# Channel maxima from magnitudes and channel scales from two powers, in the expert stage of a decoder layer

### What is the reference?

```python
def smooth_quant_linear(x, w):              # x [512, C], w [O, C]
    amax_x = max(abs(x), axis=0)            # per channel, over the tokens
    amax_w = max(abs(w), axis=0)
    s = sqrt(maximum(amax_x, EPS) / maximum(amax_w, EPS))
    s = maximum(s, EPS)
    xs = x / s
    ws = w * s
    x_scale = maximum(max(abs(xs), axis=-1), EPS) / 127
    w_scale = maximum(max(abs(ws), axis=-1), EPS) / 127
    x_q = clip(round(xs / x_scale), -127, 127)
    w_q = clip(round(ws / w_scale), -127, 127)
    return x_q @ w_q.T * x_scale * w_scale.T

h = smooth_quant_linear(xe, guw)
gate, up = split(h, 2, axis=-1)
out = smooth_quant_linear(silu(gate) * up, dw)
```

### Which lines change?

ScalarE writes the magnitudes of the tokens to a free tile (Abs). VectorE takes the maximum of the first two token tiles and the last two, and then of the two halves, in place of one reduction with absolute values. The floor on the scale moves ahead of the square root (its square is applied to the ratio), and GpSimd forms both the root and its reciprocal, as powers 0.5 and -0.5, in place of a reciprocal on VectorE. In the attention sections ScalarE's Abs of the first linear stands behind the last work of section t = 3, and that of the second behind the exponentials of section t = 2.

```diff
@@ -452,6 +452,12 @@
                 return w_raw[:, :, D // 2:D]
             return (scaled_x, scaled_w)[i][:, :, 0:CHANNELS[which]]
+        def magnitudes(e, which):
+
+            if which:
+                return (w_raw if e == B - 1 else scaled_w)[:, :, D // 2:D]
+            return scaled_w[:, :, :]
+
         ring = [ctx.enter_context(nc.psum_tensor(f"ring{i}", [P, 512], F32)) for i in range(RING)]
         s_ps = ctx.enter_context(nc.psum_tensor("s_ps", [P, 2, 512], F32))
         n_ps = ctx.enter_context(nc.psum_tensor("n_ps", [P, 2, 512], F32))
@@ -494,13 +500,14 @@
         std_ready = sem("std_ready")
         normed = sem("normed")
         ew_loaded = sems("ew_loaded")
+        x_abs_ready = sems("x_abs_ready")
+        x_half_ready = sems("x_half_ready")
         x_top_ready = sems("x_top_ready")
         columns_loaded = [sem(f"columns_loaded{j}") for j in range(len(COLUMNS))]
         columns_done = sem("columns_done")
         floored = sem("floored")
         small_done = sem("small_done")
         ratio_ready = sems("ratio_ready")
-        root_ready = sems("root_ready")
         s_ready = sems("s_ready")
         x_scaled = sems("x_scaled")
         w_scaled = sems("w_scaled")
@@ -809,7 +816,8 @@
             def roots(e, which):
                 kc = CHANNELS[which] // P
                 pool.wait_ge(ratio_ready[which], e + 1)
-                power(tiny[:, 2, 0:kc], tiny[:, 1, 0:kc], 0).then_inc(root_ready[which], 1)
+                power(tiny[:, 2, 0:kc], tiny[:, 1, 0:kc], 0).then_inc(s_ready[which], 1)
+                power(tiny[:, 3, 0:kc], tiny[:, 1, 0:kc], 1).then_inc(s_ready[which], 1)
             def expert_deviation(e):
                 pool.wait_ge(e_var_ready, e + 1)
@@ -964,6 +972,21 @@
                     act.wait_ge(filled[k_out], done)
                 act.activation(att_hi[:, :, :], ring[k][:, :].rearrange("p (g t) -> p g t", g=KT), ACT.Copy)\
                     .then_inc(att_hi_ready, 1)
+
+            def magnitude(e, which):
+                if which == 0:
+                    act.wait_ge(normed, e * TT + TT)
+                    if e == 0:
+                        act.wait_ge(columns_done, len(COLUMNS))
+                    else:
+                        act.wait_ge(q_ready[1], 2 * e * TT)
+                else:
+                    act.wait_ge(act_ready, e + 1)
+                    if e == B - 1:
+                        for i_h in range(2):
+                            act.wait_ge(h_ready[i_h], 2 * 2 * FT)
+                act.activation(magnitudes(e, which), expert_tokens(e, 0, which)[:, :, 0:CHANNELS[which]],
+                               ACT.Abs).then_inc(x_abs_ready[which], 1)
             def channel_rows(e, which):
                 C = CHANNELS[which]
@@ -1146,6 +1169,8 @@
                         silu(b - 1)
                     if more:
                         exponential(*following(b, t))
+                    if expert and t == 2:
+                        magnitude(b - 1, 1)
                     if expert and t == 3 and more:
                         quantised(b - 1, 1, 1)
                     if more:
@@ -1161,6 +1186,8 @@
                         x_high(0, 1)
                     if more:
                         q_out(*following(b, t))
+                if b < B - 1:
+                    magnitude(b, 0)
                 if expert and b < B - 1:
                     expert_normalise(b - 1)
             up_high(1)
@@ -1176,6 +1203,7 @@
             def beside(b, f, late):
                 if (b, f, late) == (0, 0, 0):
+                    magnitude(B - 1, 0)
                     scales_row(B - 2, 1)
                     transposed_out(B - 2, 1, 1)
                 if (b, f, late) == (0, 2, 1):
@@ -1196,6 +1224,8 @@
                     silu(B - 1)
                     act.wait_ge(b2_loaded, 16)
                     act.activation(b2_hi[:, :], b2_raw, ACT.Copy).then_inc(b2_hi_ready, 1)
+                if (b, f, late) == (2, 0, 0):
+                    magnitude(B - 1, 1)
                 if (b, f, late) == (2, 2, 0):
                     channel_rows(B - 1, 1)
                 if (b, f, late) == (2, 3, 0):
@@ -1379,13 +1409,16 @@
             def channel_top(e, which):
                 C = CHANNELS[which]
-                if which == 0:
-                    dve.wait_ge(normed, e * TT + TT)
+                level = magnitudes(e, which)
+                dve.wait_ge(x_abs_ready[which], e + 1)
                 if (e, which) == (B - 1, 1):
                     for i_h in range(2):
                         dve.wait_ge(h_ready[i_h], 2 * 2 * FT)
-                dve.tensor_reduce(top[:, 0:C], expert_tokens(e, 0, which)[:, :, 0:C].rearrange("p t c -> p c t"),
-                                  AX.X, ALU.max, apply_absolute_value=True).then_inc(x_top_ready[which], 1)
+                dve.tensor_tensor(level[:, 0:2, :], level[:, 0:2, :], level[:, 2:4, :], ALU.max)\
+                    .then_inc(x_half_ready[which], 1)
+                dve.wait_ge(x_half_ready[which], e + 1)
+                dve.tensor_tensor(top[:, 0:C], level[:, 0, :], level[:, 1, :], ALU.max)\
+                    .then_inc(x_top_ready[which], 1)
             def channel_ratio(e, which):
@@ -1397,16 +1430,11 @@
                                   AX.X, ALU.max).then_inc(drained[k], 1)
                 dve.wait_ge(drained[k], done)
                 dve.wait_ge(floored, 2)
-                dve.scalar_tensor_tensor(tiny[:, 1, 0:kc], amax[:, 0:kc], Q_EPS,
-                                         inv_top_w[:, e, first:first + kc], ALU.max, ALU.mult)\
+                link = linked(e, which, 0)
+                link(dve.scalar_tensor_tensor(tiny[:, 0, 0:kc], amax[:, 0:kc], Q_EPS,
+                                              inv_top_w[:, e, first:first + kc], ALU.max, ALU.mult))
+                dve.tensor_scalar(tiny[:, 1, 0:kc], tiny[:, 0, 0:kc], Q_EPS * Q_EPS, None, ALU.max)\
                     .then_inc(ratio_ready[which], 1)
-
-            def channel_scale(e, which):
-                kc = CHANNELS[which] // P
-                link = linked(e, which, 0)
-                dve.wait_ge(root_ready[which], e + 1)
-                link(dve.tensor_scalar(tiny[:, 2, 0:kc], tiny[:, 2, 0:kc], Q_EPS, None, ALU.max))
-                dve.reciprocal(tiny[:, 3, 0:kc], tiny[:, 2, 0:kc]).then_inc(s_ready[which], 1)
             def scale_tokens(e, which):
                 C = CHANNELS[which]
@@ -1644,8 +1672,6 @@
                     channel_ratio(b - 1, 0)
                 features(*following(b, t), 0)
                 features(*following(b, t), 1)
-                if expert and t == 0:
-                    channel_scale(b - 1, 0)
                 add_residual(b, t)
                 if t == TT - 1:
                     variance(b)
@@ -1653,7 +1679,6 @@
                     x_low(0, 1)
                 if expert and t == 2:
                     channel_ratio(b - 1, 1)
-                    channel_scale(b - 1, 1)
                 if expert and t == 3:
                     linear_out(b - 1, 1)
                 mask_state(*following(b, t), 0)
@@ -1703,7 +1728,6 @@
                     expert_variance(B - 2)
                     channel_ratio(B - 1, 0)
                 if (b, f, late) == (0, 2, 0):
-                    channel_scale(B - 1, 0)
                     expert_shift(B - 2)
                 if (b, f, late) == (0, 3, 1):
                     scale_tokens(B - 1, 0)
@@ -1725,8 +1749,6 @@
                     channel_top(B - 1, 1)
                 if (b, f, late) == (2, 1, 0):
                     channel_ratio(B - 1, 1)
-                if (b, f, late) == (2, 1, 1):
-                    channel_scale(B - 1, 1)
                 if (b, f, late) == (2, 2, 1):
                     scale_tokens(B - 1, 1)
                     row_scale(B - 1, 1, 0)
@@ -1876,7 +1898,7 @@
                 C = CHANNELS[which]
                 for i, item in enumerate((RS, SS)):
                     k, free, _ = expert_slot(e, which, item)
-                    pe.wait_ge(s_ready[which], e + 1)
+                    pe.wait_ge(s_ready[which], 2 * e + 2 - i)
                     need(pe, drained[k], free)
                     for c in range(C // P):
                         last = pe.transpose(ring[k][:, bass.ts(c, P)],
```

### Where does the old version spend its time?

How to read it: one execution, slowest core, us unless ns; L and a number is a source line. 1 busy time by engine, 2 the same in 40 slices (tenths; PEclk the granted TensorE clock), 3 DMA queues, 4 the chain that set the end, 5 groups by cost and what they waited for, 6 DMA issues and landing times.

```text
span 1053.3 us, 13235 instructions
## 1 busy us (share of the span) xinstructions
PE 973.0 (92%) x4864; PEld 782.2 (74%) x4864; DVE 726.4 (69%) x1057; ACT 415.1 (39%) x654; POOL 439.6 (42%) x288
## 2 busy tenths in 40 slices
PE   4799989889998999789999999999999999999995
PEld 3677767667766777578787788888777788788884
DVE  4655785878586867859657767575787767676655
ACT  4432245534543463444524333334234433233320
POOL 2233322252235215544436454365446535455540
PEclk9999999999998999989999999999999999999998
DMA  9422100121013020523122223223222412223201
GB/s 329 146 75 90 50 31 12 60 82 40 11 51 130 21 76 6 215 78 132 59 86 78 102 88 132 99 75 130 80 76 85 163 60 76 76 75 115 75 13 40
DMA packets 44494, 89.99 MB, mean 85 GB/s; under 512 B 3088, under 2 KB 14224, under 8 KB 44432
## 3 DMA queue, kind: packets, MB, share of 16 engines
q1 hardware_dynamic: 35888, 84.44, 23.0%
q10 hardware_dynamic: 8544, 4.73, 1.5%
HBM read 79.72 MB, written 9.44 MB: 85 GB/s over the span
## 4 chain that ended last, share of the span: by engine, by line
PE 57%; DVE 12%; issue 12%; POOL 10%; ACT 6%; DMA 2%; SPq 1%; POOLq 0%; ACTq 0%; DVEq 0%
PE ring L221 7%; PE ring L223 7%; PE ring L222 7%; PE s_ps L221 6%; PE s_ps L223 6%; PE s_ps L222 6%; PE s_ps L1958 4%; POOL scaled_x L770 2%; POOL hid L786 2%; PE s_ps L1826 2%; PE ring L1916 1%; POOL xT_lo L740 1%; PE ring L1797 1%; DVE swish L1549 1%; PE n_ps L221 1%
## 5 line engine op out<-in xcount | busy, mean ns | idle before, releaser
L774 POOL TENSOR_TENSOR up_lo<-up_raw,up_hi 128x1280 fp32r<-128x1280 f32 x44 | 132.3, 3007 | 92.4 <-ACT up_hi L1023 92.4
L1089 ACT ACTIVATE swish<-s_ps 128x512 f32<-128x512 f32 x88 | 51.9, 589 | 241.9 <-PE s_ps L1958 241.2
L786 POOL TENSOR_TENSOR hid<-hid 128x512 f32<-128x512 f32 x44 | 57.5, 1307 | 208.7 <-DVE hid L1555 208.7
L221 PE MATMUL ring<-w_hi,xT_hi 128*128 128x512 f32 x256 | 103.4, 404 | 11.8 <-DVE w_lo L1242 11.8
L1549 DVE TENSOR_TENSOR swish<-swish,weightT_odd 128x512 f32<-128x512 f32 x44 | 53.3, 1211 | 84.2 <-ACT swish L1089 84.2
L222 PE MATMUL ring<-w_hi,xT_lo 128*128 128x512 f32 x256 | 102.6, 401 | 0.0
L1549 DVE TENSOR_TENSOR swish<-swish,weightT_even 128x512 f32<-128x512 f32 x44 | 51.7, 1175 | 73.4 <-ACT swish L1089 73.0
L223 PE MATMUL ring<-w_lo,xT_hi 128*128 128x512 f32 x256 | 102.2, 399 | 0.0
L779 POOL TENSOR_TENSOR down_lo<-down_raw,down_hi 128x640 fp32r<-128x640 f32 x44 | 80.3, 1825 | 6.7 <-ACT down_hi L1032 6.7
L740 POOL TENSOR_TENSOR xT_lo<-xT_raw,xT_hi 128x512 fp32r<-128x512 f32 x16 | 20.6, 1290 | 146.1 <-ACT xT_hi L901 141.2
L754 POOL TENSOR_TENSOR rot_b<-qk,ropes 128x512 f32<-128x512 f32 x32 | 41.6, 1300 | 79.3 <-ACT qk L920 79.3
(11 more groups left out here) (264 smaller groups left out, 2495.5 us busy)
## 6 DMA issues: line engine op xcount, KB each, us to landing
up_raw<-in_stream_up SPq DMA_DIRECT2D x44, 640.0 KB, 4.3
down_raw<-in_stream_down SPq DMA_DIRECT2D x44, 320.0 KB, 2.9
x_tok<-in_x SPq DMA_DIRECT2D x4, 1024.0 KB, 5.8
w_raw<-in_w SPq DMA_DIRECT2D x4, 1024.0 KB, 5.3
scaled_w<-in_w1T SPq DMA_DIRECT2D x4, 1024.0 KB, 5.4
x_scratch<-scaled_x SPq DMA_DIRECT2D x8, 512.0 KB, 4.3
xT_raw<-in_xT ACTq DMA_DIRECT2D x14, 256.0 KB, 2.7
x_even<-x_scratch SPq DMA_DIRECT2D x3, 1024.0 KB, 7.8
```

The lines of the kernel that those rows point to most:

```text
L221: pe.matmul(out, lhs_hi, rhs_hi, start=start, stop=False)
L774: pool.tensor_tensor(up_lo[:, n % 2, :], up_raw[:, n % 2, :], up_hi[:, n % 2, :].bitcast(F32), ALU.subtract).then_inc(up_lo_ready, 1)
L786: pool.tensor_tensor(hid[:, 2, :], hid[:, 0, :], hid[:, 1, :], ALU.add).then_inc(sum_ready, 1)
L1089: act.activation(swish[:, choice, :], h_ps[0][:, :], ACT.Silu).then_inc(swish_ready, 1)
```

### How long did it take before?

| what | value |
|---|---|
| time, median of 3 (lowest to highest) | 1055.17 us (1053.6 to 1055.49) |
| the profiled execution's own time | 1055.14 us |
| span of its trace | 1053.3 us |
| TensorE busy, share of the span | 973.0 us, 92% |
| VectorE busy | 726.4 us, 69% |
| ScalarE busy | 415.1 us, 39% |
| GpSimd busy | 439.6 us, 42% |
| granted TensorE clock, mean | 0.982 |

### What was predicted before the run?

TensorE, busy 92% of the span, was taken to bound the kernel through its waits for VectorE or ScalarE. Losses of 6.6, 0.9 and 1.5 us, less 1.2 and 1.5 us, made 6.3 us slower: 1061.5 us, between 1055.5 and 1066.5 us.

### Did it help?

Slower: a run takes 1.4% more time than it did.

The changed kernel took 1070.17 us, the median of four runs (1069.83 to 1072.11), against 1054.38 us for the kernel before in the same series. The ratio is 1.0139, with a 95% interval of 1.0124 to 1.0155: 15.8 us slower by the medians. The profiled execution took 1070.04 us, and its trace spans 1068.2 us.

The account below looks back on a forecast made before the run.

Parts of the forecast that it names:

- The late maxima and features: Second linear, experts 0 to 2: Abs behind the exponentials delays the maxima, so the next features come some 2.6 us later.
- The clock: TensorE behind its waits: the prediction named no change of its clock and gave no time for one.
- The sum: Losses and gains added: 7.8 us slower, or 6.3 us after 1.5 us from VectorE's freed time; 6.6 us from three experts.
- The size of a wait: Second linear, experts 0 to 2: features 2.6 us later, less 0.4 us from GpSimd's powers, taken as 2.2 us each.
- 0.4 us from the powers: Second linear: powers on GpSimd give back 0.4 us, as VectorE no longer waits 0.8 us ahead of the next state.
- The first linear: Section t = 0: Abs and maxima end 0.3 us later, 0.9 us in three; the earlier scale gives back 1.2 us.
- The start of the feed-forward stage: Abs delays the copy that TensorE already awaits for 3.4 us: about 1.5 us lost.
- What is given back: VectorE's freed time may return 1.5 us of the 7.8 us loss, leaving 6.3 us.
- The rival forecast: Scaling steps after each expert's scale shorten by 2 to 3 us, outweighing late maxima: 1052 us; faster by over 0.2%: 0.14.

### Why was the prediction wrong?

The forecast was 1061.5 us, between 1055.5 and 1066.5 us, slower. The kernel became slower, at 1070.17 us, and the place of the loss was named; its size was not. The main cause is that ScalarE's Abs of the second linear stands behind the exponentials and makes the channel maxima late, three times; TensorE stands still for them, and its clock then drops to half. With these three reductions alone put back on VectorE, and all else of the change kept, the kernel took 1054.53 us, against 1054.4 to 1055.7 us for the kernel before.

- **The late maxima and features: right.** It was forecast that the next tile's features start 2.6 us later, since they stand behind the maxima in VectorE's order. Counted from the statistics of the tile before, they started at 24.23 us before (185.16 less 160.93) and at 26.81 us after (185.49 less 158.68): 2.58 us.
- **The clock: the step that failed.** The sum had 2.2 us for each expert and nothing for TensorE's clock behind the wait. TensorE stood for 3.13 us and, with only two transposes between, for 1.23 us more. Its granted clock then was 0.50 to 0.52 of full speed for some 7 us, the 1.2 GHz level, and matmuls took 0.63 instead of 0.40 us. In the other two batch rows the clock had fallen by the end of the first wait, of 3.13 and 2.23 us: the two transposes right behind it took 0.69 and 0.66 us instead of 0.44 us. In the Trainium skill, "TensorE: Matmul & The Clock Gate", section "HAM oscillation — how this bites in real kernels", it is told that a wait between bursts of matmuls, there for a DMA, lets the clock fall, so that the next burst starts slow. This trace agrees, with a wait for VectorE: 0.63 us for a matmul behind it. With 13 matmuls of no use put into each of the three waits, and the maxima just as late, the clock stayed at 1.00 behind them, the three stretches behind took 3.11, 3.51 and 3.15 us less, and the kernel took 1062.01 us. So about 8 of the 15.8 us lost came back by the clock alone; a part of it, in the last batch row, is not the wait's, since that stretch ran at a clock of 0.84 even with the three reductions put back, against 0.74 with the change. That the remaining loss is close to the forecast is partly luck, as the points below show: the waits were longer than forecast, and more was given back.
- **A price that was there to be read.** What the clock costs could have been taken from the kernel before: behind its wait of 4.58 us for the state, TensorE's next 16 matmuls took 2.03 us at a clock of 0.50, and 16 such matmuls behind a wait of 0.82 us took 1.12 us at 1.00.
- **The size of a wait: too small.** The forecast had 2.6 us for it less 0.4 us from the powers. The stretch from the statistics of token tile t = 1 to those of t = 2 grew by 3.65, 3.65 and 2.53 us. The features took 2.36 us for two in the first two cases, against 1.28 us before, since their new time falls on GpSimd's `xT_lo`, which started 0.09 us ahead of them; that is 1.08 us twice. In the third no `xT_lo` runs there, they took 1.29 us, and the growth of 2.53 us is near the forecast 2.6 us. With the features moved ahead of the maxima, away from `xT_lo`, none of them took over 0.70 us. The 0.4 us from the powers came: with the three reductions put back and the powers kept, the stretch behind was 0.53 and 0.55 us shorter than before in the first two cases. In the Trainium skill, "SBUF — State Buffer", section "SBUF: two separate sides", VectorE, in an instruction with two SBUF inputs, and a GpSimd instruction that reads SBUF are said to share a pair of ports, which the first to start holds for its whole instruction while the other is blocked. The features have two SBUF inputs, and the first of the two took 1.755 us beside GpSimd's 1.30 us and 0.681 us before the change, without it, which agrees.
- **The first linear: nearly nothing, as forecast.** It was 0.3 us for the later maxima less 0.4 us for the earlier scale, three times. The longest wait for the state became 4.78 us instead of 4.58 us, TensorE's three waits for the scale fell from 5.6 to 4.1 us in all, and putting the first linear's maxima back as well moved the time from 1054.53 to 1053.85 us, which is within the intervals.
- **The start of the feed-forward stage: right.** A loss of about 1.5 us was forecast from Abs ahead of a copy that TensorE awaits. The wait went from 3.4 to 5.2 us, and the 73 us around it became 1.90 us longer.
- **What is given back: the size by luck.** Some 1.5 us were forecast from VectorE's freed time. What gave about as much is the missing wait for a scale: TensorE had waited 1.70 us at 770.67 us for the last expert's second scale, which VectorE finished; with the powers on GpSimd that wait is gone, and the 60 us around it became 1.68 us shorter. Another 1.6 us of the difference between the two profiles lie ahead of the first statistics (at 56.87 us before, at 55.25 us after); their cause stays open. The rival forecast, that lighter work on VectorE would save 2 to 3 us for each expert and outweigh the late maxima, did not come: TensorE's waits for a scale became 1.5 us shorter in experts 0 to 2 together, and 1.7 us in the last.

### What carries over to other kernels?

Work moved off a busy engine has to be placed in the other engine's fixed order, and that place sets when its result comes: here Abs of 1.04 us made a result come 2.6 us later, although the reduction after it was shorter. When a change adds a wait of some microseconds to TensorE, price what follows it too: read the granted clock behind waits of the same size, and if it falls there, add the time that the next matmuls take at the lower level. Where a moved instruction lands beside a GpSimd one in time is worth a look as well; here one instruction took 2.6 times as long.

### What did the runs show that was not expected?

- The fall of the clock cost more than the forecast of the whole wait: 3.1 to 3.5 us for each wait of 3.1 and 1.2 us (in the third, 2.2 and 1.2 us).
- Thirteen matmuls of no use, 3.11 us in each of the three waits, made the kernel 8.2 us faster than the changed kernel without them.
- With short gaps of 0.2 to 0.7 us in place of the long wait the granted clock still fell in one batch row and not in the next, though their gaps differ by no more than 0.02 us. In the kernel with the features ahead of the maxima, the 7 us behind them, in the second batch row and then in the third (columns as above):

```profile
186.00:193.00 7.00, 6.30 (x26) 4.91 (x26) 2.38 (x7) 0.60 (x1) 4.02 (x5) 0.76 0.00 0
290.50:297.50 7.00, 6.28 (x33) 4.96 (x32) 3.91 (x8) 1.26 (x3) 5.63 (x6) 1.00 0.00 1
```
